# One early piece of the maximum instead of two in each step of the stage beside the expert tiles

## What was changed

One constant is changed. In every step of the stage, VectorE takes one piece, not two, ahead of the product of the step's tile; the other pieces of the step follow the product. TensorE's order in steps with a tile stays as it is, as it puts one piece behind the gate projection and the others behind the turn of the hidden rows in either case. In step 30 the turned maximum comes one piece earlier on both engines and in the ring of banks.

```diff
-E_EARLY = 2
+E_EARLY = 1
...
 def early_pieces(n):
     return PLAN.get(("experts", n), NOTHING)[1][:E_EARLY]
 
 def late_pieces(n):
     return PLAN.get(("experts", n), NOTHING)[1][E_EARLY:]
```

## The computation

```python
x = layernorm(x + linear_attention(x))          # x: (4, 1024, 128), 16 heads of 8
h = x + softmax_attention(rmsnorm(x, g1))       # causal, rotary, 16 heads of 8
y = h + moe(rmsnorm(h, g2))                     # 8 experts, the best 2 of each token, hidden 384
x = layernorm(x + y)
# moe of one token: sum over its 2 experts of w * ((silu(z @ wg[e]) * (z @ wu[e])) @ wd[e])
# softmax: the scores of a row less the row's maximum, exp, divided by their sum
```

## The kernel as it stood

| | before |
|---|---|
| median of 3 runs | 1207.28 us (1205.43 to 1209.91) |
| profiled execution | 1210.21 us |
| its span | 1208.5 us |
| TensorE busy | 999.8 us (83%) |
| VectorE busy | 822.0 us (68%) |
| ScalarE busy | 588.2 us (49%) |
| GpSimd busy | 408.9 us (34%) |
| line 1448, reduction of a piece, VectorE | 608 of them, 360.9 us, 656 ns each |
| line 1709, product of gate and up, VectorE | 92 of them, 50.7 us, 551 ns each |
| span from 620.00 to 646.40 us: TensorE, VectorE busy | 25.09 us, 17.21 us |
| span from 646.40 to 665.00 us: TensorE, VectorE busy | 13.34 us, 17.93 us |

### Its profile

How to read it: one execution, slowest core, us unless ns; L and a number is a source line. 1 busy time by engine, 2 the same in 40 slices (tenths; PEclk the granted TensorE clock), 3 DMA queues, 4 the chain that set the end, 5 groups by cost and what they waited for, 6 DMA issues and landing times.

```text
span 1208.5 us, 24536 instructions
## 1 busy us (share of the span) xinstructions
PE 999.8 (83%) x8420; PEld 583.0 (48%) x8488; DVE 822.0 (68%) x1933; ACT 588.2 (49%) x984; POOL 408.9 (34%) x594
## 2 busy tenths in 40 slices
PE   4865799988656999889988899889888899898892
PEld 1542233335532333357774333357774333287892
DVE  6335978765779787755778787753778787046774
ACT  1432065666320656755442556665442556755561
POOL 3330011225310114255531114255531353223771
PEclk8786899999868999999999999999999999989996
DMA  3503231143032000331250000331250010031422
GB/s 111 162 2 90 72 121 62 66 141 102 8 101 65 13 4 18 103 109 27 54 155 15 20 3 16 100 102 36 56 153 18 13 30 16 11 92 59 121 69 83
DMA packets 66142, 78.50 MB, mean 65 GB/s; under 512 B 12694, under 2 KB 47766, under 8 KB 65766
## 3 DMA queue, kind: packets, MB, share of 16 engines
q1 hardware_dynamic: 60134, 64.86, 18.8%
q0 software_dynamic: 5888, 12.07, 4.1%
HBM read 52.12 MB, written 27.92 MB: 66 GB/s over the span
## 4 chain that ended last, share of the span: by engine, by line
PE 47%; DVE 27%; issue 7%; ACT 7%; DVEq 4%; POOL 4%; DMA 3%; SPq 1%; POOLq 0%; ACTq 0%
DVE MXP L1448 9%; PE PS L816 9%; PE PS L799 7%; PE PS L741 6%; PE PS L861 5%; ACT WORK L1053 4%; PE PS L640 3%; PE PS L623 2%; PE PS L660 2%; PE PS L870 2%; PE PS L647 2%; DVE WORK L1709 1%; PE PS L668 1%; PE PS L744 1%; POOL out_rows L1185 1%
## 5 line engine op out<-in xcount | busy, mean ns | idle before, releaser
L1053 ACT ACTIVATE WORK<-PS 128x1024 f32<-128x1024 f32 (+3 forms) x384 | 292.1, 813 | 278.0 <-PE PS L799 277.1
L1448 DVE TENSOR_REDUCE MXP<-PS 128x1 f32<-128x512 f32 (+3 forms) x608 | 360.9, 656 | 57.9 <-PE PS L741 21.8
L1145 POOL TENSOR_SCALAR_AFFINE_SELECT WORK<-WORK 128x256 f32<-128x256 f32 (+1 forms) x384 | 189.2, 501 | 577.7 <-ACT WORK L1053 477.6
L741 PE MATMUL PS<-KS,QS 128*128 128x512 bf16 (+3 forms) x726 | 218.2, 339 | 44.2 <-DVE MXP L1448 30.5
L799 PE MATMUL PS<-QS,KS 128*128 128x512 bf16 (+3 forms) x742 | 174.5, 329 | 15.1 <-ACT WORK L1053 9.9
L816 PE MATMUL PS<-WORK,VS 128*9 128x512 f32 (+3 forms) x1536 | 161.3, 492 | 7.8 <-POOL WORK L1145 6.9
L741 PEld LDWEIGHTS PS<-KS,QS 128*128 128x128 bf16 x768 | 75.3, 99 | 187.5 <-DVE MXP L1448 143.2
L1185 POOL DMA_INDIRECT out_rows<-WORK,SCATTER x92 | 94.8, 1031 | 118.6 <-ACT WORK L1083 107.6
L799 PEld LDWEIGHTS PS<-QS,KS 128*128 128x128 bf16 x768 | 64.9, 98 | 91.5 <-ACT WORK L1053 45.9
L744 PE MATMUL PS<-CSTB 128*128 128x128 bf16 x512 | 102.3, 227 | 3.0 <-DVE MXP L1448 1.9
L1018 ACT COPY WORK<-PS 128x512 f32<-128x512 f32 x128 | 74.3, 589 | 49.1 <-PE PS L623 49.0
(11 more groups left out here) (218 smaller groups left out, 1386.0 us busy)
## 6 DMA issues: line engine op xcount, KB each, us to landing
q_parts<-PARTS SPq DMA_DIRECT2D x48, 128.0 KB, 2.3
QS<-q_parts SPq DMA_DIRECT2D x64, 96.0 KB
KS<-k_parts SPq DMA_DIRECT2D x64, 96.0 KB
QS<-q_parts SPq DMA_DIRECT2D x64, 64.0 KB
KS<-k_parts SPq DMA_DIRECT2D x64, 64.0 KB
k_parts<-PARTS SPq DMA_DIRECT2D x24, 128.0 KB, 2.5
KS<-out_rows SPq DMA_DIRECT2D x6, 512.0 KB, 6.0
XT<-in_x_cols SPq DMA_DIRECT2D x4, 512.0 KB, 3.6
```

Of the source, the lines that this page charges most:

```text
L741: last = nc.tensor.matmul(PS[:, bank, m * n:(m + 1) * n], QS[:, 2 * g + j // 2, tile(qt)], KS[:, 4 * g + j, k0:k0 + n], start=True, stop=n ...
L1053: nc.scalar.activation(probs[:, at % 2, 2 * pair:2 * pair + 2, 0:n], PS[:, 2 * pair:2 * pair + 2, 0:n], ACT.Exp, scale=SCALE).then_inc(exp ...
L1145: pool.affine_select(out=v, in_=v, compare_op=ALU.is_ge, fill=0.0, base=0, pattern=[[0, heads], [1, P]], channel_multiplier=-1).then_inc(d ...
L1448: nc.vector.tensor_reduce(MXP[:, slot, heads[0]:heads[0] + len(heads), qt], src, AX.X, ALU.max).then_inc(ring_read, 1)
```

## Forecast, written ahead of the run

A loop of VectorE and TensorE was taken to bound the twelve steps shared by pieces and tiles; TensorE's gaps, about 1.4 us, plus 0.2 us give 1.6 us a stage, 3.2 us for two: 1204.1 us, range 1200.0 to 1208.0 us.

## Measured

New time over old: 0.9925, so faster.

The changed kernel takes 1199.46 us (median of 7 runs, 1197.0 to 1201.86), the kernel before 1207.93 us (7 runs, 1205.43 to 1209.91). The ratio is 0.9925 with a 95% interval of 0.9909 to 0.9941, so 7.1 to 11.0 us faster. The profiled execution of the changed kernel took 1198.44 us, its span is 1196.7 us.

The account below looks back on a forecast made before the run.

Parts of the forecast that it names:

- The loop through the product: Steps 18 to 23, two stages: early second piece delays the product and next up projection; removing it saves 1.6 us a stage.
- The maximum comes 0.6 us sooner for its stores and loads, for which I count nothing: At the turned maximum: one piece less ahead makes it ready 0.6 us sooner; counted as no gain.
- one reduction still covers TensorE's turn: At the turned maximum: one reduction of some 0.65 us, instead of two of 1.29 us, still covers the turn.
- the strongest way to a slower kernel: VectorE waits some 0.6 us for turned maximum in four batches, tile gaps move elsewhere: 2.4 us more; slower by over 0.5%: 0.06.

## Looking back

### Why the prediction had the direction right and the size wrong

The change came out 8.5 us faster by the medians, 7.1 to 11.0 us by the interval of the ratio; forecast were 3.2 us, 1204.1 us with a range of 1200.0 to 1208.0 us. The measured 1199.46 us lie below it.

**The main cause, stated outright.** The gain has two parts, each large when made alone: the steps beside the expert tiles, and the turned maximum, that is, the row maxima of a group of heads, which TensorE turns in step 30, VectorE splits, and a store and a load bring to the attention. With one early piece in the steps beside the tiles and the turned maximum left where it was, the kernel took 1202.55 us; with the turned maximum moved and the tile steps left, 1203.83 us; with both, 1199.46 us; with neither, 1207.93 to 1209.22 us. The forecast had the first part and counted nothing for the second. In the traces, the four stretches from the first reduction of a piece to the ninth exponential of the attention take 178.5 us with neither, 174.3 us with the tile steps alone, 175.8 us with the maximum alone and 171.9 us with both.

**The loop through the product: right, and a little too small.** The prediction said that VectorE's second early piece, which TensorE issues behind up, down and turn, held back the product of gate and up, and with it the next up projection. The trace after shows it: no up projection of these steps waits for the product, and a step lasts 2.86 us, not 3.30 us. With the tile steps changed alone, the two stages with tiles are 1.97 us shorter each. The term was 1.6 us a stage, made of TensorE's gaps of 0.35, 0.19 and 0.46 us, a guess of 0.4 us for the steps not looked at, and 0.2 us for the product that VectorE no longer has ahead of its run of reductions. With steps 20 to 23 changed alone 1.47 us a stage came back; steps 18 and 19 give the other 0.5 us.

**The step that failed: "The maximum comes 0.6 us sooner for its stores and loads, for which I count nothing".** The earlier maximum was given no price, and the path through its store and load was the one that held up the attention. In the kernel before, the first scores of each of the four attentions wait for exactly that load, 0.23, 1.30, 0.29 and 0.28 us, 2.1 us in all. These waits stand in the trace of before and weren't looked up. What sets the start of attention is the later of two things, TensorE's last piece and the load of the split maximum. Before, it was the load. The maximum is ready 0.3 us sooner in each stage, 1.2 us in all, and the waits are gone. Moved alone, it saved 2.7 us in its trace and 4.6 us by the medians (3.9 to 8.2 us by the interval), where the forecast had 0. A part of that is luck: 0.85 us of the wait of 1.30 us was a store that took 2.36 us instead of 1.51 us, which the earlier maximum happened to avoid, and 0.8 us more was a slow beginning of the same attention. The Trainium skill's page "DMA: Bandwidth & Descriptors", section "Rules for kernel authors", advises issuing a transfer early and waiting on its semaphore late, so that its fixed cost overlaps compute. The trace agrees: in three of the four stages 1.51 to 1.52 us pass from the issue of the store of the maximum to the issue of its load, and some 4.7 us from the store's issue to the scores that wait, and a transfer begun 0.3 us sooner let TensorE go on without a wait. One piece of 0.6 us ahead of it is free, two cost 3.1 us (1202.55 against 1199.46 us), three 9.3 us (1208.72 us); with none the time stays, 1199.97 us.

**That one reduction still covers TensorE's turn: wrong in a small way.** VectorE now idles 0.41 us before that reduction, since its semaphore's count includes the turned maximum. So the maximum is ready 0.3 us sooner and not 0.6 us. What this delays costs nothing that can be measured: with the turned maximum ahead of all three pieces it is ready 0.6 us sooner still, and the kernel takes 1199.97 us, the changed kernel's time.

**That VectorE would wait for the turn in each of four batches, 1209.7 us: the strongest way to a slower kernel didn't come.** The wait came, 0.41 us in each batch, but the path through the load of the maximum got shorter by more.

**What stays open.** The move of the turned maximum alone measured 3.9 to 8.2 us. Its trace accounts for 2.7 us: 1.3 us of an earlier maximum and the waits that go with it, 1.9 us together, and 0.8 us at the beginning of the second attention. In that beginning, and in all four of the kernel with three pieces ahead, TensorE had idled 0.83 to 1.97 us, and its mean granted clock was 0.72 to 0.82 from the first exponential to the ninth, so that this stretch took 9.5 to 10.2 us, not 8.7 us. The granted level is 1.2 GHz for a part of the stretch and 2.4 GHz for the rest. The wait alone isn't the cause: with three pieces ahead, the lower level was there before the wait in three of the four attentions (in the third from 665.40 us on, the wait beginning at 667.87 us), and only in the second did it come behind the wait. The Trainium skill's page "TensorE: Matmul & The Clock Gate", section "HAM oscillation — how this bites in real kernels", tells of a kernel in which waits for DMA put the following matmuls at the lower clock; the two second attentions, where the level fell behind a wait for DMA of 1.25 and 1.30 us, agree with this, the other three don't show it. Four added matmuls in the gap brought all four stretches back to 1.00 and 8.73 us. But the median time with those matmuls was 1209.6 us, no less than the 1208.72 us without. And the slowest beginning of all, 11.0 us at a mean clock of 0.69 with steps 20 to 23 changed alone, stood in the fastest of that kernel's ten executions. So the low clock is not shown to cost time in the median, and why a maximum 0.3 us earlier in each batch moves the median by 4 us or more isn't settled. One trace can't settle it: outside those four stretches, where all eight kernels do the same work, the traces take from 1023.6 to 1030.5 us. In the changed kernel itself, the stretches from the first reduction to the ninth exponential account for 6.7 of the 8.5 us; the other 1.8 us stay open.

### What to carry to other kernels

When a reordering moves an item that a store and a load hang on, look up in the trace what ends the wait at the far end of that load before giving it a zero; a quarter of a microsecond of wait there is a sign that the path binds, and whatever is put ahead of the item then adds to the time. In an in-order engine, an item whose input the other engine issues late should not stand ahead of an item whose output that engine needs soon. Moving one item at a time, none, one, two and three places, shows where the gain saturates.

### What the runs showed of the hardware

The store and the load of the maximum didn't always take the same time. From the issue of the store to the issue of the load behind it, it was 1.51 to 1.52 us in most stages, but 2.36 us in the second stage of the kernel before, 2.58 us with the tile steps changed alone and 2.73 us with steps 20 to 23 changed alone. In these kernels the store came 0.3 us later after the negation than in the changed one, where it took 1.51 us. With three pieces ahead it was 2.46 us in the first stage, and 2.84 us with the added matmuls. What the slow stores met was a transfer of the instruction queue, q8. The windows from the store of the second stage to its load, before and then in the changed kernel (queue, packets, MB and share of the DMA engines; the issue with its KB and its us to landing):

```profile
q1 hardware_dynamic: 112, 0.02, 4.8%
q8 instruction: 1, 0.02, 2.2%
...
max_parts<-MPARTS SPq DMA_DIRECT2D x1, 24.0 KB, 2.3
...
q1 hardware_dynamic: 112, 0.02, 6.5%
...
max_parts<-MPARTS SPq DMA_DIRECT2D x1, 24.0 KB, 1.4
```

The traces of the eight kernels hold 128 stores of a maximum. Eight of them took 2.07 to 2.84 us to the issue of their load, and beside each of these a packet of 16 KB on q8 began within 0.4 us of the store's issue. One took 1.69 us, and a q8 packet ran from 0.44 us ahead of it to 0.49 us behind its issue. The other 119 took 1.51 to 1.53 us, and in 118 of them no q8 packet ran in between. No run moved such a packet alone, so the two are seen to go together in time, without an exception, and the cause isn't shown by an experiment.

TensorE's granted clock at the start of attention doesn't follow the wait alone, and neither does the time of the first eight exponentials follow the clock alone. The clock was 0.82 after a wait of 1.30 us, 0.98 to 1.00 where there was none, and 1.00 after one of 0.3 us or, in the kernel with steps 20 to 23 changed alone, of 0.6 us. With the tile steps changed alone the second attention began after a wait of 1.51 us with the lower level, and still took 8.72 us to the ninth exponential:

```profile
391.67:394.20 2.53, 2.17 (x6) 0.27 (x4) 0.00 (x0) 2.53 (x3) 0.81 (x2) 0.51 0.04 15
394.20:400.39 6.19, 6.01 (x52) 2.38 (x53) 4.36 (x8) 2.91 (x7) 2.39 (x6) 1.00 0.00 0
```

So 2.5 us at the lower level right behind the first exponential cost nothing there, while in the kernel before the same level 0.7 us later, from 393.80 to 397.20 us, went with 0.8 us more.
